# Two experts to a turn in the second experts' loop, with the first products in three pairs of banks

### What does this kernel compute?

```python
mu = xt.mean(-1); var = ((xt - mu) ** 2).mean(-1)
xn = (xt - mu) * rsqrt(var + eps)
xe = xn[None] * ln_g[:, None] + ln_b[:, None]
h = gelu(einsum('end,edh->enh', xe, W1) + b1[:, None])     # 64 -> 256
y = einsum('enh,ehd->end', h, W2) + b2[:, None]            # 256 -> 64
out = (weights[:, :, None] * y_of_the_top_two).sum(axis=1)
```

### What was edited?

TensorE takes two experts to a turn: the four units of first products of experts e and e+1, then four half output products, one unit behind: the second half of expert e-1, both halves of e, and the first half of e+1. From the third expert on, the first products rotate over three pairs of banks (0, 2 and 6) in place of two, so that they wait for the Gelu three units back. The count of output products goes by halves. Bank 7, which the back-transposes used, now belongs to a pair, so those and the transposes of the convolution weights go through bank 4, behind the turn's first unit and a wait for the weighing that frees the bank. Experts 0 and 1 of group 0 keep their order. On VectorE the weighing of e-1 comes first in a turn, then the group's other work (a quantise step, the statistics or the normalisation), then the weighing of e.

```diff
+        E2_PAIRED = 2
+        def unit_bank(n):
+            return 2 * (n % 2) if n < 2 * E2_PAIRED else (0, 2, 6)[(n - 2 * E2_PAIRED) % 3]
...
+            def paired(i, e, prev):                       # VectorE
+                if e == 2 and prev is not None:
+                    experts_finish(dve, mm, prev, bank=4)
+                if prev == 0 and e == 4:
+                    taps_vector(dve, 4)
+                    taps_vector(dve, 6)
+                if prev == 0 and e == 6:
+                    taps_vector(dve, 11)
+                if e >= 1:
+                    weigh(i, e - 1)
+                else:
+                    weigh(prev, E2 - 1)
+                if prev is None:
+                    quantise(dve, e)
+                elif e == 2:
+                    ln_stats(dve, prev, X[:, prev * TG:(prev + 1) * TG, :], m["q_var"])
+                elif e == 6:
+                    norm(prev, TG, 2)
+                weigh(i, e)
+                if prev is None:
+                    quantise(dve, e + 1)
...
                 for u in range(U2):                       # ScalarE
-                    h = u % 2
-                    act.wait_ge(*mm["h_ps"](i * U2 + u + 1))
-                    act.wait_ge(*mm["o_ps"](i * E2 + u // 2 + 1))
+                    n = i * U2 + u
+                    act.wait_ge(*mm["h_ps"](n + 1))
+                    act.wait_ge(*mm["o_ps"](n + 1))
...
-            def group(i, prev):                           # TensorE
-                for e in range(E2):
-                    hidden(i, e)
...
-                    if e >= 1:
-                        outp(i, e - 1)
-                    elif prev is not None:
-                        outp(prev, E2 - 1)
...
+            def paired(i, e, prev):
+                hidden(i, 2 * e)
+                if prev is not None and e == 2:
+                    pe.wait_ge(*mm["w"](2 + i * E2 + 1))
+                    experts_back(pe, mm, E2, prev, bank=4)
+                if prev == 0 and e == 4:
+                    pe.wait_ge(*mm["w"](2 + i * E2 + 3))
+                    taps_tensor(pe, 1)
+                if prev == 0 and e == 6:
+                    pe.wait_ge(*mm["w"](2 + i * E2 + 5))
+                    taps_tensor(pe, 9)
+                for u in range(2 * e + 1, 2 * e + 4):
+                    hidden(i, u)
+                if e >= 1:
+                    outp(i, e - 1, 1)
+                else:
+                    outp(prev, E2 - 1, 1)
...
+                outp(i, e, 0)
+                outp(i, e, 1)
+                outp(i, e + 1, 0)
```

More of the change, by code:

```diff
@@ L1468, in add_weighed, with weigh_wait @@
                     between(i, p)
-        def weigh_wait(dve, mm, pairs, landed, i, p):
+        def weigh_wait(dve, mm, pairs, landed, i, p, halves=1):
             per = pairs - 1
-            dve.wait_ge(*mm["o_ps"](i * pairs + p + 1 + mm["o_ps"].lead))
+            dve.wait_ge(*mm["o_ps"]((i * pairs + p + 1) * halves + mm["o_ps"].lead))
             if isinstance(i, int) and i == 0 and p == 0:
@@ L1571, in dw_pool, with experts_back @@
                                      dw_raw[:, t:t + 1], 0.0, ALU.mult, ALU.add))
-        def experts_back(pe, mm, pairs, i):
+        def experts_back(pe, mm, pairs, i, bank=7):
             pe.wait_ge(*mm["acc"](1 + (i + 1) * (pairs - 1)))
@@ L1577, in experts_back, with experts_finish @@
             for t in range(4):
-                last = pe.transpose(ps[:, 7, t * P:(t + 1) * P], out_acc[i % 2][:, t * P:(t + 1) * P], ident[:, :])
+                last = pe.transpose(ps[:, bank, t * P:(t + 1) * P], out_acc[i % 2][:, t * P:(t + 1) * P], ident[:, :])
             last.then_inc(mm["t_ps"].sem, 1)
-        def experts_finish(dve, mm, g):
+        def experts_finish(dve, mm, g, bank=7):
             xs = X[:, g * TG:(g + 1) * TG, :]
             dve.wait_ge(*mm["t_ps"](g + 2))
-            dve.tensor_tensor(xs, xs, ps[:, 7, :].rearrange("p (t c) -> p t c", c=C), ALU.add).then_inc(mm["ta"].sem, 1)
+            dve.tensor_tensor(xs, xs, ps[:, bank, :].rearrange("p (t c) -> p t c", c=C), ALU.add).then_inc(mm["ta"].sem, 1)
             dve.wait_ge(*mm["ta"](g + 2))
@@ L2270, in build @@
         e2 = signals((G, "var rstd xu once fs lg_ps ft_ps ft"), (1, "sub exp top dt_ps dt"), (2 + G * U2, "act"), (G * U2, "h_ps"),
-                     (2 + G * E2, "o_ps w"), (1 + G * (E2 - 1), "acc"), (1 + G, "t_ps ta"))
-        e2["o_ps"].lead = 2
+                     (4 + G * U2, "o_ps"), (2 + G * E2, "w"), (1 + G * (E2 - 1), "acc"), (1 + G, "t_ps ta"))
+        e2["o_ps"].lead = 4
+        E2_PAIRED = 2
+        def unit_bank(n):
+            return 2 * (n % 2) if n < 2 * E2_PAIRED else (0, 2, 6)[(n - 2 * E2_PAIRED) % 3]
         disp_six = disp_dram[1].rearrange("(g a) e s -> g (a e s)", a=2)
@@ L2322, in taps_tensor @@
                 pe.wait_ge(*m["d_cw"](1))
-                pe.wait_ge(*e2["dt"](1))
                 for t in range(8):
-                    last = pe.matmul(ps[0:C, 6, t * C:(t + 1) * C], wv[:, t, :], ident[0:C, 0:C], is_transpose=True)
+                    last = pe.matmul(ps[0:C, 4, t * C:(t + 1) * C], wv[:, t, :], ident[0:C, 0:C], is_transpose=True)
                 last.then_inc(m["q_wps"].sem, 1)
             if u == 9:
[L2328 to L2331, removed]
+                pe.matmul(ps[0:C, 4, 0:C], wv[:, 8, :], ident[0:C, 0:C], is_transpose=True).then_inc(m["q_wps2"].sem, 1)
         def taps_vector(dve, u):
@@ L2338, in taps_vector @@
                     dve.wait_ge(*m["q_wps"](1))
-                last = dve.tensor_copy(cw_t[h * C:(h + 1) * C, 0:8, :], ps[0:C, 6, :].rearrange("p (t o) -> p t o", o=C))
+                last = dve.tensor_copy(cw_t[h * C:(h + 1) * C, 0:8, :], ps[0:C, 4, :].rearrange("p (t o) -> p t o", o=C))
                 if h == 1:
@@ L2343, in taps_vector @@
                 dve.wait_ge(*m["q_wps2"](1))
-                dve.tensor_copy(cw_t[0:C, 8, :], ps[0:C, 6, 0:C])
-                dve.tensor_copy(cw_t[C:P, 8, :], ps[0:C, 6, 0:C]).then_inc(m["q_w"].sem, 1)
+                dve.tensor_copy(cw_t[0:C, 8, :], ps[0:C, 4, 0:C])
+                dve.tensor_copy(cw_t[C:P, 8, :], ps[0:C, 4, 0:C]).then_inc(m["q_w"].sem, 1)
         def e2_vector(dve):
@@ L2369, in weigh @@
             def weigh(i, e):
-                weigh_wait(dve, mm, E2, s_landed[1], i, e)
+                weigh_wait(dve, mm, E2, s_landed[1], i, e, halves=2)
                 dve.scalar_tensor_tensor(out_acc[i % 2][:, :] if e == 0 else weighed[e % 2], ps[:, 4 + e % 2, :], b2_6[:, e:e + 1],
@@ L2380, in norm, with early @@
                 last.then_inc(m["q_u"].sem, count)
-            def group(i, prev):
-                for e in range(E2):
-                    if prev == 0:
-                        for u in {2: (4, 6), 4: (11,)}.get(e, ()):
-                            taps_vector(dve, u)
-                    if e >= 1:
-                        weigh(i, e - 1)
-                    elif prev is not None:
[L2390 to L2400, removed]
+            def early():
+                for e in range(E2_PAIRED):
+                    if e >= 1:
+                        weigh(0, e - 1)
+                    quantise(dve, e)
[12 more added lines that the diff above has]
+                if prev is None:
+                    quantise(dve, e)
+                elif e == 2:
[5 more added lines that the diff above has]
+                    quantise(dve, e + 1)
+            early()
+            for e in range(E2_PAIRED, E2, 2):
+                paired(0, e, None)
             for i in range(1, G):
-                group(i, i - 1)
+                for e in range(0, E2, 2):
+                    paired(i, e, i - 1)
             weigh(G - 1, E2 - 1)
@@ L2420, in e2_scalar @@
                 for u in range(U2):
-                    h = u % 2
-                    act.wait_ge(*mm["h_ps"](i * U2 + u + 1))
-                    act.wait_ge(*mm["o_ps"](i * E2 + u // 2 + 1))
-                    act.activation(hid_pair[u % 4], ps[:, 2 * h:2 * h + 2, :].rearrange("p r s -> p (r s)"), ACT.Gelu,
+                    n = i * U2 + u
+                    act.wait_ge(*mm["h_ps"](n + 1))
+                    act.wait_ge(*mm["o_ps"](n + 1))
+                    act.activation(hid_pair[u % 4], ps[:, unit_bank(n):unit_bank(n) + 2, :].rearrange("p r s -> p (r s)"), ACT.Gelu,
                                    bias=b1_6[:, u:u + 1]).then_inc(mm["act"].sem, 1)
@@ L2459, in e2_tensor @@
             pe.wait_ge(*prep["scaled"](E2))
-            pe.sem_inc(mm["o_ps"].sem, 2)
+            pe.sem_inc(mm["o_ps"].sem, 4)
             pe.sem_inc(mm["t_ps"].sem, 1)
[L2463 to L2480, removed]
-                last.then_inc(mm["o_ps"].sem, 1)
-            def group(i, prev):
-                for e in range(E2):
-                    hidden(i, e)
-                    if e == 0 and prev is None:
+            def hidden(i, u):
+                n, e, h = i * U2 + u, u // 2, u % 2
+                if n == 2 * E2_PAIRED + 2:
+                    pe.wait_ge(*mm["dt"](1))
```

(51 more changed lines are left out.)

### What did one profiled run look like?

How to read it: one execution, slowest core, us unless ns; L and a number is a source line. 1 busy time by engine, 2 the same in 40 slices (tenths; PEclk the granted TensorE clock), 3 DMA queues, 4 the chain that set the end, 5 groups by cost and what they waited for, 6 DMA issues and landing times.

```text
span 644.7 us, 10417 instructions
## 1 busy us (share of the span) xinstructions
PE 584.9 (91%) x3570; PEld 301.6 (47%) x3570; DVE 401.8 (62%) x1157; ACT 315.3 (49%) x557; POOL 275.4 (43%) x354
## 2 busy tenths in 40 slices
PE   7888795797899999999999997998999999997883
PEld 6675533693222333323324667982333333366752
DVE  6654599575688776776776755734953333437567
ACT  3334675274434344344345745455555555327484
POOL 6600704160154365598597500640434252436263
PEclk9997897587999999999999998989999999999796
DMA  4730000030552533522530100024422232000001
GB/s 119 133 48 2 2 0 2 0 67 2 138 131 68 131 72 73 118 72 67 122 73 1 34 1 0 12 54 111 94 66 66 66 67 65 1 2 2 1 2 66
DMA packets 33044, 34.62 MB, mean 54 GB/s; under 512 B 11304, under 2 KB 20544, under 8 KB 32928
## 3 DMA queue, kind: packets, MB, share of 16 engines
q1 hardware_dynamic: 32992, 33.95, 23.3%
HBM read 32.50 MB, written 1.44 MB: 53 GB/s over the span
## 4 chain that ended last, share of the span: by engine, by line
PE 74%; DVE 14%; ACT 4%; issue 3%; DMA 2%; POOL 1%; SPq 1%; DVEq 0%; ACTq 0%; POOLq 0%
PE ps L1812 9%; PE ps L1849 9%; PE ps L2479 9%; PE ps L2469 8%; PE ps L1804 8%; PE ps L423 4%; PE ps L2579 3%; PE ps L2214 2%; DVE ST L489 2%; PE ps L765 1%; DMA disp_all<-disp_dram 1%; PE ps L2889 1%; DVE tk L1091 1%; PE ps L2190 1%; PE ps L1364 1%
## 5 line engine op out<-in xcount | busy, mean ns | idle before, releaser
L1467 POOL TENSOR_TENSOR out_acc<-out_acc,tok_tmp 128x512 f32<-128x512 f32 x88 | 113.7, 1292 | 181.9 <-DVE tok_tmp L1675 90.0
L1744 ACT ACTIVATE act_pair<-ps 128x1024 f32<-128x1024 f32 x64 | 65.6, 1024 | 112.7 <-PE ps L1804 112.7
L1812 PE MATMUL ps<-tokP,w_raw 64*128 64x512 f32 x256 | 73.0, 647 | 1.0 <-DVE tok_split L1669 0.5
L1804 PE MATMUL ps<-tokP,w_raw 64*128 64x512 f32 x256 | 68.4, 611 | 3.3 <-ACT act_pair L1744 3.3
L2469 PE MATMUL ps<-tokP,w 64*128 64x512 f32 x256 | 63.8, 616 | 0.0
L1675 DVE TENSOR_TENSOR tok_tmp<-ps,disp_all 128x512 f32<-128x512 f32 x60 | 41.2, 690 | 27.1 <-PE ps L1849 20.0
L534 ACT ACTIVATE U<-X,nmr,rstd 128x64 f32<-128x64 f32 x120 | 41.8, 429 | 21.2 <-POOL nmr L512 16.6
L2372 DVE SCALAR_TENSOR_TENSOR tok_tmp<-ps,b,disp_all 128x512 f32<-128x512 f32 x28 | 21.0, 750 | 48.4 <-PE ps L2479 39.8
L2424 ACT ACTIVATE hid_four<-ps,b 128x1024 f32<-128x1024 f32 x32 | 33.9, 1112 | 29.4 <-PE ps L2469 29.4
L1669 DVE TENSOR_TENSOR hid_four<-act_pair,ps 128x1024 f32<-128x1024 f32 x32 | 39.1, 1222 | 14.8 <-PE ps L1812 12.0
L423 PE MATMUL ps<-ones 128*128 128x128 f32 x328 | 47.8, 303 | 0.0
(11 more groups left out here) (471 smaller groups left out, 1027.2 us busy)
## 6 DMA issues: line engine op xcount, KB each, us to landing
disp_all<-disp_dram SPq DMA_DIRECT2D x44, 512.0 KB, 6.5
w_raw<-in_L_ffn_w SPq DMA_DIRECT2D x4, 512.0 KB, 9.5
disp_all<-disp_dram SPq DMA_DIRECT2D x4, 384.0 KB, 5.3
XIN<-in_x SPq DMA_DIRECT2D x4, 256.0 KB, 3.6
w_raw<-in_L_ffn_W SPq DMA_DIRECT2D x2, 512.0 KB, 6.2
out<-XIN SPq DMA_DIRECT2D x4, 256.0 KB, 2.2
fc_raw<-in_L_conv_upfc_w SPq DMA_DIRECT2D x1, 512.0 KB, 5.0
w<-in_L_ffn_w SPq DMA_DIRECT2D x1, 512.0 KB, 10.6
```

What stands on the lines that cost most here:

```text
L1467: pool.tensor_tensor(out_acc[i % 2][:, :], out_acc[i % 2][:, :], weighed[p % 2], ALU.add).then_inc(mm["acc"].sem, 1)
L1744: act.activation(act_pair[n % 2][:, :], ps[:, 0:2, :].rearrange("p r s -> p (r s)"), ACT.Silu).then_inc(mm["act"].sem, 1)
L1804: last = pe.matmul(ps[:, r, :], w12_raw[half(r), 0, e, :], tokP[half(r), i * CHUNK:(i + 1) * CHUNK], start=True, stop=True)
L1812: last = pe.matmul(ps[:, 2 + r, :], w12_raw[half(r), 1, e, :], tokP[half(r), i * CHUNK:(i + 1) * CHUNK], start=True, stop=True)
```

### What were the times without the change?

| what | before |
|---|---|
| time, median of 3 (lowest to highest) | 647.13 us (646.63 to 648.42) |
| span of the profiled execution | 644.7 us |
| TensorE busy, of the span | 584.9 us (91%) |
| VectorE busy | 401.8 us (62%) |
| ScalarE busy | 315.3 us (49%) |
| GpSimd busy | 275.4 us (43%) |
| first products of this loop (L2469) | 256 records, 63.8 us |
| output products of this loop (L2479) | 256 records, 9% of the chain that ended last |
| this loop in the trace | from 429.4 us to about 558.8 us |
| TensorE busy and granted clock, 470 to 545 us | 75.00 of 75.00 us, 1.00 |

### Did it help?

About level: a run takes 0.39% more time than it did.

The changed kernel is slower: the ratio to the kernel before is 1.0039, 95% interval 1.0020 to 1.0058, with medians of 648.73 us (20 runs, 645.71 to 654.7) and 646.63 us (20 runs, 643.62 to 648.74). That is 2.5 us, between 1.3 and 3.8.

What follows compares the result with a forecast made beforehand. It took TensorE to bound the loop. The 5.7 us saved on switches was to be taken back by early idle, extra transposes and a late queue, a sum of about zero: 646.9 us, range 644.6 to 649.0.

Steps and rivals of the forecast that it cites:

- Half the changes of the matmul's shape: TensorE's loop over experts: half the switches between first and output products go, 0.38 us off each of 15 turns, 5.7 us.
- the transposes among first products: Transposes set inside first products cost an extra pair of switches, five times 0.2 us, and one wait of 0.25 us.
- Three pairs of banks keep the fourth unit of first products from waiting for its Gelu: In each turn, three bank pairs leave the fourth unit about 0.3 us of slack behind its Gelu; no new wait.
- An idle of 1.9 us for the weighing of expert 1 and 0.7 us behind quantise steps: Early in the loop, TensorE idles about 1.9 us before expert 3's output products, perhaps 0.7 us more behind quantise steps.
- The output products end 1.4 us earlier: At the loop's end, the last output products were to end near 557.4 us instead of 558.8.
- The last back-transposes start as late as before: Last group: the 2.83 us normalisation before expert 6's weighing makes later steps queue; back-transposes start near 561.1 us, as before.
- The strongest way to be slower: Each turn's fourth unit waits for its Gelu, 0.2 us in 15 turns, giving 650 us; slower by over 0.3%: chance 0.12.

### Why was the prediction wrong?

It forecast no change, 646.9 us; the kernel came out 0.39% slower (0.20 to 0.58%), 2.5 us, with a median of 648.73 us. That median is still inside the range it gave, 644.6 to 649.0 us, near its upper end, but to a slowdown of over 0.3% it had given a chance of only 0.12.

The main cause: the new turns in the first group of tokens. There the dispatch rows are still arriving from DRAM and the next stage's weights are quantised on VectorE, and two experts at a time bring TensorE too early to output products whose PSUM bank isn't free yet. It idled 4.10 us in place of 1.06, and after 3.6 us of idle in two pieces the granted clock fell from 2.4 to 1.2 GHz for 3.4 us, which cost another 1.70 us; net of the savings, the first group lost 4.26 us. With the first group put back to the old order and all else left as changed, the loop took 3.86 us less in the trace and the ratio to the kernel before went from 1.0039 (1.0020 to 1.0058) to 0.9974 (0.9941 to 1.0007). That is faster than the changed kernel, and not told from the kernel before.

- Half the changes of the matmul's shape, 0.38 us saved in a turn of two experts: right, with 0.35 us measured (7.22 us a turn against 7.57). The twelve turns of the last three groups gained 3.54 us; twelve times 0.35 is 4.20, so the transposes among first products cost 0.66 us where 1.25 had been put down. The Trainium skill, in "TensorEngine Tiling (Array Packing)", section "Key Properties", says that a change of the tiling mode drains TensorE; the trace agrees, since the 0.43 us from one pair of matmul records to the next become 0.48 to 0.53 us on either side of such a change and stay 0.43 where output products follow output products.
- Three pairs of banks keep the fourth unit of first products from waiting for its Gelu: right. The four units took 3.64 us with no idle.
- An idle of 1.9 us for the weighing of expert 1 and 0.7 us behind quantise steps: right as a mechanism, and in size 2.13 and 0.46 us. The wait for expert 0 was also longer, 1.51 us for 1.06, which the sum left out. Part of that is the transfer and not the change: the weighing of expert 0 began 8.39 us after the router's transposes in place of 8.15, and with four experts in the old order the same wait was 1.07 us in one execution and 1.50 in another.
- The output products end 1.4 us earlier: this step failed. Counted from the router's transposes they ended 0.72 us later. It took the idle as idle alone and TensorE's clock as full all the way, and 1.70 us of the difference of 2.12 is the run of first products at half clock, 5.33 us in place of 3.63. The terms it wrote down (5.7 us saved, less 1.9, 0.7 and 1.25) also add up to 1.85 and not to 1.4, and beside the clock the waits came out 0.96 us dearer than put down and the saving 0.5 smaller, against 0.59 less for the transposes. Two executions with these two waits show the fall of the clock (waits of 1.51 and 2.13 us in the changed kernel, and of 1.70 and 1.98 us in one that differs from it only in the last turn). With the waits filled by 5 and 8 small matmuls the same run took 3.63 us at a clock of 1.00, and with shorter waits in the old order it also stayed full. The Trainium skill, in "TensorE: Matmul & The Clock Gate", section "What's actually happening", describes a gate with two rates, set by how busy TensorE has been lately, and says that the same kernel can differ from run to run. The granted clock here has those two levels. What filling the waits brings in the end isn't settled: the ratio of the kernel with 5 and 8 small matmuls was 1.0031, and in its profile the clock fell at the end of the loop instead, which cost 1.6 us there.
- The last back-transposes start as late as before, since the normalisation ahead of the weighing of expert 6 makes the last weighings and sums queue: the mechanism was right. The queue cost 1.37 us, and with the normalisation moved ahead of the weighing of expert 5 the distance from the transposes behind the output products to the back-transposes fell from 3.64 to 2.27 us. But the queue was counted against a gain of 1.4 us that didn't arrive, so it was added to a loss.

The strongest way to be slower was named as a wait of the fourth unit for its Gelu. That rival was the wrong one. What came in was the price of an idle stretch beyond its length.

### What carries over to other kernels?

A longer turn saves its overhead in the steady state and pays for it wherever another engine or a transfer sets the pace; keep the old turn in the first group, where data is still arriving, and switch over once nothing late is left on the path. Work that sits between two steps of an engine, harmless in the middle of a loop, belongs elsewhere in the last turn, where the end waits for those steps. When a change lets TensorE idle for some microseconds in pieces close together, reckon with the time it then runs at half clock, here 1.7 us after 3.6 us of idle.

### What did the runs show of the hardware?

Sixteen and eighteen short matmuls on ones of 128 by 128 in a wait took 0.235 us each, and more of them than the wait holds hold up the work behind them (3.8 and 4.2 us of fillers in waits of 1.5 and 2.1 us). In both executions in which the clock fell in the first group it fell late: it was still granted in full for 1.3 us in one and 0.6 us in the other after TensorE had started again. The same 2.55 us of idle at the end of the loop was followed by a fall in two executions, both with fillers in the first group, and by none in three without; why is open. A wait between two runs of output products cost TensorE 0.18 to 0.23 us more, from start to start, than the idle that the profile lists for it. The point at which this loop was entered moved by 8 us between profiled executions with the same work ahead of it, so an effect of 1 or 2 us shows in a stretch counted from a fixed event and hardly in the kernel's time.
